# A state-space layer: the skip term D·x moved from TensorE to ScalarE, with a new order of the stages

## The edit

- The skip term leaves TensorE. ScalarE writes D times x into the accumulator tile with eight activations of 128x128, scaled by a column (`dcol`), after the state copy (`bd`) and ahead of the squares (`Osq`); TensorE's state term then waits for it. Two matmuls at the start set the accumulator up once.
- VectorE takes the products with transposed x (`xa`, `xb`) ahead of the gating pass (`Oyg`).
- TensorE does the output projection (`Oout`) ahead of the sums (`Oss`).
- The next block's `dt`, `x0` to `x8` and the end of the tables (`xe`) move one fill place forward on all engines.

```diff
-        ddiag = sb("ddiag", [P, NZ, P])
+        dcol = sb("dcol", [P, NZ])
+        y_init = sem("y_init")
...
-                    for d in range(NZ):
-                        nc.vector.tensor_scalar(ddiag[:, d, :], ident[:, :], dcol[:, d:d + 1], None, ALU.mult)
...
-        PE_ORDER = "e0 xa xb e1 gb a0 F1 a1 dx F2 yo d0 a2 Oss Oout d1 a3 F3 d2 st F4 d3 F5".split()
+        PE_ORDER = "e0 xa xb e1 gb a0 F1 a1 F2 yo d0 a2 Oout Oss d1 a3 F3 d2 st F4 d3 F5".split()
         PE_FILL = {(0, "F1"): "z0 z1", (0, "F2"): "z2 n0 n1", (0, "F3"): "z3 n2 n3 z4", (0, "F4"): "z5 z6", (0, "F5"): "z7",
-                   (1, "F2"): "b0 b1 b2 b3", (1, "F4"): "dt x0", (1, "F5"): "dT x1",
-                   (2, "F1"): "x2", (2, "F2"): "x3", (2, "F3"): "cs x4", (2, "F4"): "x5", (2, "F5"): "x6",
-                   (3, "F1"): "x7", (3, "F2"): "t3 x8"}
-        ACT_ORDER = "e0 e1 a0 F0 Osq bd F1 a1 F2 a2 F6 a3 F3 F4 F5".split()
+                   (1, "F2"): "b0 b1 b2 b3", (1, "F3"): "dt x0", (1, "F4"): "dT x1", (1, "F5"): "x2",
+                   (2, "F1"): "x3", (2, "F2"): "x4", (2, "F3"): "cs x5", (2, "F4"): "x6", (2, "F5"): "x7",
+                   (3, "F1"): "x8", (3, "F2"): "t3"}
+        ACT_ORDER = "e0 e1 a0 F0 bd dx Osq F1 a1 F2 a2 F6 a3 F3 F4 F5".split()
...
-                    (1, "F2"): "b0 b1 b2 b3", (1, "F4"): "dt x0", (1, "F5"): "x1",
-                    (2, "F0"): "h0", (2, "F1"): "x2 h1 p1", (2, "F2"): "x3 h2", (2, "F3"): "cs x4 h3", (2, "F4"): "x5 h4", (2, "F5"): "we x6",
-                    (3, "F0"): "h5", (3, "F1"): "x7 h6", (3, "F2"): "x8 h7", (3, "F4"): "xe"}
-        DVE_ORDER = "Oyg xa xb gb ce a0 F0 a1 F1 a2 F2 Orv a3 Ores F3 sa F4".split()
+                    (1, "F2"): "b0 b1 b2 b3", (1, "F3"): "dt x0", (1, "F4"): "x1", (1, "F5"): "h0 x2",
+                    (2, "F0"): "h1", (2, "F1"): "x3 h2 p1", (2, "F2"): "x4 h3", (2, "F3"): "cs x5 h4", (2, "F4"): "x6 h5", (2, "F5"): "we x7",
+                    (3, "F0"): "h6", (3, "F1"): "x8 h7", (3, "F3"): "xe"}
+        DVE_ORDER = "xa xb Oyg gb ce a0 F0 a1 F1 a2 F2 Orv a3 Ores F3 sa F4".split()
...
-                    (1, "F1"): "b0 b1 b2 b3", (1, "F4"): "x0 dT",
-                    (2, "F0"): "x1", (2, "F1"): "p1 x2", (2, "F2"): "x3", (2, "F3"): "cs x4", (2, "F4"): "x5",
-                    (3, "F0"): "x6", (3, "F1"): "x7", (3, "F2"): "t3 x8", (3, "F3"): "xe", (3, "F4"): "wd"}
+                    (1, "F1"): "b0 b1 b2 b3", (1, "F3"): "x0", (1, "F4"): "dT x1",
+                    (2, "F0"): "x2", (2, "F1"): "p1 x3", (2, "F2"): "x4", (2, "F3"): "cs x5", (2, "F4"): "x6",
+                    (3, "F0"): "x7", (3, "F1"): "x8", (3, "F2"): "t3 xe", (3, "F4"): "wd"}
...
-                    if s == "dx":
-                        prev(dveO, pe, t, "yg", c)
-                        for d in range(NZ):
-                            mm = nc.tensor.matmul(psY[:, d * P:(d + 1) * P], ddiag[:, d, :], xs[:, p, d, tok], start=(d % 4 == 0), stop=False, skip_group_check=True)
                     if s == "yo":
                         dveB.wait(pe, t, f"ce_{c}")
                         actB.wait(pe, t, f"bd1_{c}")
+                        actB.wait(pe, t, f"dx_{c}")
...
+                for i in range(2):
+                    mm = nc.tensor.matmul(psY[:, i * 512:(i + 1) * 512], ones[:, :], wcf[:, 0, :], start=True, stop=True)
+                mm.then_inc(y_init, 1)
...
+                    if s == "dx":
+                        if mode == FIRST and c == 0:
+                            act.wait_ge(y_init, 1)
+                        prev(dveO, act, t, "yg", c)
+                        if c == 0:
+                            dveA.wait(act, t, f"s{NZ-1}")
+                        for d in range(NZ):
+                            ins = nc.scalar.activation(psY[:, d * P:(d + 1) * P], xs[:, p, d, c * P:(c + 1) * P], ACT.Copy, scale=dcol[:, d:d + 1])
+                        actB.inc(ins, f"dx_{c}")
```

More of the change, by code:

```diff
@@ L107, in first_layer @@
             bnv = sb0("bnv", [P, KC])
-            dcol = sb0("dcol", [P, NZ])
             rmsw = sb0("rmsw", [P, DIN // P])
@@ L328, in first_layer @@
                     units.append(("O", f"{s[1:]}_{(c - 1) % CH}"))
-                elif s not in ("dx", "yo", "d0", "d1", "d2", "d3"):
+                elif s not in ("yo", "d0", "d1", "d2", "d3"):
                     units.append(("B", f"{s}_{c}"))
@@ L360, in first_layer @@
         peB = Count(sem("pe_b"), per_chunk(*[s for s in PE_ORDER if s[0] not in "FO"]))
-        peO = Count(sem("pe_o"), per_chunk("ss", "out"))
+        peO = Count(sem("pe_o"), per_chunk("out", "ss"))
         conv = lambda d: [f"h{d}", f"ca{d}", f"cb{d}", f"cc{d}", f"g{d}"] + ([f"s{d-1}"] if d else [])
@@ L374, in first_layer @@
         actZ = Count(sem("act_z"), [f"th{d}" for d in range(NZ)])
-        actB = Count(sem("act_b"), per_chunk("E0", "E1", "n0", "x0", "bd0", "bd1", "n1", "x1", "n2", "x2", "n3", "x3"))
+        actB = Count(sem("act_b"), per_chunk("E0", "E1", "n0", "x0", "bd0", "bd1", "dx", "n1", "x1", "n2", "x2", "n3", "x3"))
         actO = Count(sem("act_o"), per_chunk("sq"))
```

## What the kernel has to compute

```
xn  = layernorm(groupnorm(x)) * ln_w + ln_b
z, xBC, dt = split(xn @ in_proj_w.T)            # 1024, 1152, 16
xBC = silu(causal_conv4(xBC) + conv1d_b)
xh, B, C = split(xBC)                            # 16 heads x 64, 64, 64
dt  = softplus(dt + dt_bias);  A = -exp(A_log)
h_t = h_(t-1) * exp(dt_t * A) + dt_t * x_t B_t   # scan over tokens
y   = h_t C_t + D * xh                           # D * xh: the skip term
y   = rmsnorm(y * silu(z)) * rms_w
out = relu(batchnorm(conv1x1(y @ out_proj_w.T)))
x   = x + out
```

## The kernel as it stood

| | |
|---|---|
| median of 3 runs | 4541.09 us (4536.38 to 4543.2) |
| the profiled execution's own time | 4538.06 us |
| its span | 4536.2 us |
| TensorE busy over the span | 4007.8 us (88%) |
| VectorE busy | 2786.4 us (61%) |
| ScalarE busy | 1687.8 us (37%) |
| GpSimd busy | 820.9 us (18%) |
| TensorE busy in 250 to 384 us (a stretch as long as one block) | 128.60 of 134.00 us |
| ScalarE busy in the same stretch | 62.55 of 134.00 us |

### One profiled run, no edit

The page is one execution under the profiler, slowest core; times in us unless marked ns, Lnnn a source line. Parts: engine busy times, 40 slices in busy tenths (PEclk is TensorE's granted clock), DMA queues, the critical chain, the costliest instruction groups (busy, mean ns, idle before and its releaser), DMA issues. The chain is left out here.

```text
span 4536.2 us, 55301 instructions
## 1 busy us (share of the span) xinstructions
PE 4007.8 (88%) x19160; PEld 2827.2 (62%) x19160; DVE 2786.4 (61%) x5240; ACT 1687.8 (37%) x2714; POOL 820.9 (18%) x985
## 2 busy tenths in 40 slices
PE   2699999999999999999958999999812999999998
PEld 1466666666666666666635666666512777777776
DVE  5576666777666777766635666666674554555553
ACT  1354444454444444444422222222101444444442
POOL 3121222121221212122110000000011122222221
PEclk9799999999999999999979999999855999999999
DMA  8222222322222222232120111111202454555543
GB/s 317 101 101 84 101 99 87 106 92 97 95 94 99 94 102 96 87 103 92 66 90 13 64 59 58 57 57 48 78 32 62 151 152 136 159 156 155 145 137 84
DMA packets 162511, 454.56 MB, mean 100 GB/s; under 512 B 21784, under 2 KB 24168, under 8 KB 161856
## 3 DMA queue, kind: packets, MB, share of 16 engines
q1 hardware_dynamic: 143824, 402.47, 25.4%
q0 software_dynamic: 18416, 48.55, 5.0%
HBM read 372.00 MB, written 79.44 MB: 100 GB/s over the span
## 5 line engine op out<-in xcount | busy, mean ns | idle before, releaser
L590 PE MATMUL ring<-xnh,wt 128*128 128x512 f32 x1152 | 486.9, 423 | 9.3 <-ACT xnh L737 6.5
L592 PE MATMUL ring<-xnh,wt 128*128 128x512 f32 x1152 | 461.4, 401 | 0.0
L591 PE MATMUL ring<-xnl,wt 128*128 128x512 f32 x1152 | 461.3, 400 | 0.0
L700 PE MATMUL ring<-wcf,yb 128*128 128x512 f32 x1024 | 457.7, 600 | 0.0
L929 DVE SCALAR_TENSOR_TENSOR cv<-raw,cw,cv 128x512 f32<-128x512 f32 x432 | 355.3, 822 | 97.2 <-ACT cv L773 81.7
L969 DVE TENSOR_TENSOR es<-es,gm 128x512 f32<-128x512 f32 x256 | 206.5, 812 | 310.4 <-ACT es L797 310.3
L1847 ACT CAST wdh<-wdr 128x1024 fp32r<-128x1024 f32 x176 | 184.2, 1048 | 470.8 <-PE psD L1832 289.2
L700 PEld LDWEIGHTS ring<-wcf,yb 128*128 128x128 f32 x1024 | 190.7, 191 | 215.8 <-issue 215.8
L1917 DVE TENSOR_TENSOR wdl<-wdr,wdh 128x1024 fp32r<-128x1024 f32 x176 | 215.2, 1224 | 178.0 <-ACT wdh L1847 178.0
L1945 DVE TENSOR_TENSOR al<-av,ah 128x512 fp32r<-128x512 f32 (+1 forms) x176 | 121.8, 692 | 326.5 <-ACT ah L1864 326.5
L590 PEld LDWEIGHTS ring<-xnh,wt 128*128 128x128 f32 x1152 | 223.3, 194 | 113.1 <-issue 50.4
(11 more groups left out here) (309 smaller groups left out, 8107.0 us busy)
## 6 DMA issues: line engine op xcount, KB each, us to landing
wt<-win_split SPq DMA_DIRECT2D x288, 512.0 KB, 3.2
wdr<-in_w_down SPq DMA_DIRECT2D x176, 512.0 KB, 3.8
wur<-in_w_up SPq DMA_DIRECT2D x32, 682.5 KB, 5.3
rows<-xrow SPq DMA_DIRECT2D x64, 272.0 KB, 2.1
gx<-in_x_ch SPq DMA_DIRECT2D x8, 2048.0 KB, 14.0
xc<-in_x_ch SPq DMA_DIRECT2D x16, 1024.0 KB, 5.0
xres<-in_x_tok SPq DMA_DIRECT2D x64, 256.0 KB, 3.7
tokens<-xres SPq DMA_DIRECT2D x64, 256.0 KB, 2.0
```

The lines of the kernel that those rows point to most:

```text
L590: nc.tensor.matmul(out[:, :], wt[:, s, 0, q], xnh[:, i, :], start=(i == 0), stop=False)
L591: nc.tensor.matmul(out[:, :], wt[:, s, 0, q], xnl[:, i, :], start=False, stop=False)
L592: mm = nc.tensor.matmul(out[:, :], wt[:, s, 1, q], xnh[:, i, :], start=False, stop=(i == KC - 1))
L700: mm = nc.tensor.matmul(out[:, :], yb[:, d, :], wcf[:, d, :], start=(d == 0), stop=(d == NZ - 1))
```

## On the chip

The edit cost 2.0% of the run time.

The changed kernel takes 4629.25 us (median of 4 runs, 4628.53 to 4630.26) against 4540.99 us before (4 runs): 88.3 us slower, ratio 1.0196 with a 95% interval of 1.0178 to 1.0214. That lies outside the stated range, 4500 to 4605 us.

The account below looks back on a forecast made before the run. TensorE was taken to set the pace in the first layer. Per block, 0.4 us won less 1.4 us for the clock gave net 1 us lost, 16 us in all: 4556 us, range 4500 to 4605.

Parts of the forecast that it names:

- the sign: Whole kernel: predicted slower, 4556 us, with chances of 0.52 for slower, 0.2 for same and 0.28 for faster.
- TensorE sets the pace, and 131 us of its work go: First layer: removing the diagonal-D matmuls saves about 2.05 us a chunk over 64 chunks, 131 us if nothing waited.
- ScalarE's skip term takes 2.6 us a chunk and the state term will wait for it: Second and fourth chunks: eight ScalarE pieces take 2.6 us after gating, delaying the state term; about 1 and 1.2 us lost.
- the 3 and 4 us forecast: New TensorE idle gaps in a block, expected to be 3 and 4 us long and to leave the clock at 0.50 afterwards.
- The third chunk wins about 1.6 us: Third chunk of a block: projections cover the chain that writes D times x, so about 1.6 us is won.
- The earlier end of the tables gives back about 1 us a block: First-chunk term: the next block's tables end ahead of the last masked product, returning about 1 of 2.05 us won.
- The clock costs 1.4 us a block: After the new TensorE gaps the clock stands at 0.50 for a while, estimated at 1.4 us a block on average.
- The sum: Per block: chunk gains and losses come to 0.4 us won; with 1.4 us for the clock, net 1 us lost.
- The other side: Strongest way to faster: VectorE runs ahead with convolutions moved forward, gaps shorten, half the matmul time is kept: 4480 us; faster 0.28.

## Afterwards

### Why the prediction was wrong: the sign held, the place of one piece of the tables and the clock were mis-sized

**Main cause.** The change puts the last piece of the next block's tables on VectorE ahead of the last mask and the residual of a block. VectorE waits there for a late tanh of ScalarE and then works 2 us on the piece, while TensorE soon has nothing to do but the product with that mask. With this one piece put back the changed kernel took 4551.7 us instead of 4629.25, so it makes 77.6 of the 88.3 us. 23.5 us of that is idle time of TensorE (span less busy time in the two profiles), and 53.3 us is that the same matmuls take longer. At a block's end the granted clock stood at 0.59, 0.50 and 0.89 over three stretches of 5 us after the idle, and with the piece put back at 0.66 in one stretch. In the kernel before, the same move alone cost 35 us, with a clock of 0.51, 0.50 and 0.97 at a block's end.

**TensorE sets the pace, and 131 us of its work go.** Right as a count: the matmuls went. But the skip term moved alone to ScalarE, with the other engines' orders as before, gave 4545.97 us against 4539.15, so nothing was won. 69.8 us came back as longer busy time of TensorE and 73.3 us as idle time: taking work from it turned into waits for VectorE and GpSimd, and its granted clock over the whole span was 0.929 against 0.943. Whether those two were late by their own pace or because ScalarE now does the skip term ahead of what they need is not shown.

**ScalarE's skip term takes 2.6 us a chunk and the state term will wait for it.** Right: 2.41 us, and 66.6 us of waits in all. The gaps were smaller than the 3 and 4 us forecast: 1.55 us in the second chunk of a block and 1.93 us in the fourth. There VectorE's convolutions, moved forward, no longer stood as long before the products: VectorE came free 3.6 us after the start of the transposes before, and 0.6 us after it now. These waits do not make the loss: with the skip term taken back to TensorE in the changed kernel the time rose by another 28.6 us.

**The third chunk wins about 1.6 us.** Wrong. One projection there waited 4.07 us for the ring bank of the output projection, which now stands ahead of the sums and so gave its bank to an earlier user; VectorE frees that bank only with the residual. The prediction followed the skip term's chain and did not work out anew who gets which bank. The wait is 62.9 us over the kernel. Still, undoing the swap does not pay: with the sums ahead again it fell to 8.1 us and the kernel took 27 us more, with 18.8 and 10.8 us of waits of the sums for GpSimd and ScalarE.

**The earlier end of the tables gives back about 1 us a block.** This is the step that failed. It was the right place, the delay of the last masked product, but the 1 us was put there without a working, and the piece cost 77.6 / 16 = 4.9 us a block, the clock included: 23.5 / 16 = 1.5 us of idle time and 53.3 / 16 = 3.3 us of longer busy time. The wait of the gram product that it takes away (1.8 us in a block before) did not make up for it: behind the gap of 3.37 us, with 0.97 us after it, the clock was low for about 10 us.

**The clock costs 1.4 us a block.** Mis-sized too. The same TensorE work took 96.6 us longer, 6.0 us a block; this holds part of the 4.9 us above. Not all of it need be the clock; but the granted clock, 0.94 over stretches of one block after and mostly 0.97 to 1.00 before, is of that size: by an estimate 0.05 x 140 = 7 us a block. The stretch of 0.50 from which the forecast took its 1.4 us followed waits of at most 1.8 us, not gaps of 3 or 4, so it was no measure of what the new gaps cost.

**The sum.** 0.4 us won a block less 1.4 us for the clock was forecast, 1 us lost. Measured is 88.3 / 16 = 5.5 us lost. Without the tables' piece the forecast comes to nothing won or lost, and the kernel with that piece put back lost 10.7 / 16 = 0.7 us a block; that these lie close is partly luck, since the third chunk waited 4.07 us where 1.6 us had been forecast as won, and the forecast gaps were too long. The other side, VectorE running further ahead, was partly real (the gap of the fourth chunk) but outweighed.

What stays open is how the remaining 10.7 us split: with the tables' piece put back the changed kernel is still 0.28% (0.18 to 0.38) slower than before, with 66.7 us of waits for the skip term and 62.9 us for the bank, and no run took these two away together without bringing others in. It is also open why the order of sums and output projection is worth 27 us in one kernel and 41 in the other (there with runs up to 23 us apart).

### What to carry to other kernels

Where an engine that sets the pace has only one dependent product left, look at what the other engine does right before it: here a piece of 2 us of the next block's work placed there cost 4.9 us a block, most of it as slower matmuls. When matmuls are taken from TensorE, first ask which engine it will meet next, and what stands behind the work that another engine takes over; 131 us moved alone were worth nothing here. And the longest wait in a list need not be a loss that can be had back: one of 62.9 us was cheaper here than the order that avoided it.

### What was not expected of the hardware

In the changed kernel the lower clock came in every block at the same three places (0.93 or 0.94 over stretches of one block). Behind one gap of 3.37 us with another of 0.97 us after it, more was forgone in clock (5.1 us) than in idle time (4.3 us), though the kernel before had lost up to 3.4 us there. The length of a gap alone did not set the price: after 4.07 us of waiting in the third chunk the clock was 0.67 and 0.99 over 5 us each, 1.7 us forgone. In the fourth chunk, after 1.93 us of waiting for the skip term, it was 0.66 over 5 us, and the sixteen matmuls of the state term took 2.77 us instead of 2.02. What sets the price stays open. The 128x128 activations with a column as scale each show 353 ns, but eight in a row took 2.41 us, so they follow each other at 0.30 us.
